# A residual layer norm over a dense 8192 x 8192 product: epilogue stages spread over more tiles, ScalarE makes the output rows, and the first 48 tiles are loaded in smaller parts

## The chip, the cores and the metric

The kernel runs on one core of a Trainium2 chip. The metric is the device time of one execution in microseconds (us), as the median of several runs. TensorE (PE) does the matrix products, VectorE (DVE) and ScalarE (ACT) the elementwise work, GpSimd (POOL) a little of it, and SyncE (SP) issues nearly all DMA transfers.

## The reference

```python
def _layernorm(x, axis=-1, eps=1e-05):
    m = jnp.mean(x, axis=axis, keepdims=True)
    v = jnp.var(x, axis=axis, keepdims=True)
    return (x - m) / jnp.sqrt(v + eps)

def _L0_gnn_ref(input, A, W):
    return A @ (input * W)

def reference(x, adj, L0_gnn_W):          # x 8192x128, adj 8192x8192, W 128, all float32
    return _layernorm(x + _L0_gnn_ref(x, adj, L0_gnn_W), axis=-1)
```

The adjacency matrix is 268 MB and is read once; everything else is small beside it.

## The kernel before

**Tiles.** The host lays `adj` out as 256 tiles of 1 MB: 16 groups of 512 output rows, each with 16 tiles `k` of 512 columns of `adj`. A tile is 128 partitions x 4 chunks x 512. The tile order is `tile_at`: the first six groups are interleaved (tiles 0 to 95 visit group 0 to 5 for `k` = 0, then for `k` = 1, and so on), the other ten follow one by one, 16 tiles each.

**Precision.** Each fp32 tile is split in two: ScalarE rounds it to `a_hi` (L341), VectorE subtracts to get the rest, `a_lo` (L420). TensorE then makes three products for each of the four chunks, x_hi*a_hi (L539 or L590), x_lo*a_hi (L546), x_hi*a_lo (L554 or L596): 12 matmuls of 512 columns for a tile, summed in a PSUM bank of the group (transposed: features on partitions, rows along the free dimension).

**Rings.** `raw` holds 8 tiles, `a_hi` and `a_lo` three each. SP loads tile t when VectorE has made the low part of tile t-8 (L269). ScalarE splits tile t when VectorE is done with t-3 and TensorE has used its high part (L336, L337). VectorE needs the products of t-3 (L417).

**Pieces.** Tiles 0 to 3 (`FINE`) come from an array `head` in quarters of 256 KB; tiles 4 to 31 (`HALVED` = 28) come in halves; the rest whole. While a tile is "paced" (the first 32) ScalarE splits it in quarters, TensorE works chunk by chunk, and its low products run three chunks behind.

**Epilogue of a group.** `epilogue_from(g)` gives a tile from which the stages count: 95, 105, ... 225 for g = 0 to 13 and 239 for g = 14. After the split of tile `epilogue_from(g) + n`, each engine runs the stages with that n, in its own program order:
- n = 3, VectorE `weigh` (L434): yT = sums * W + residual.
- n = 4, ScalarE `split_planes` (L350): yT as two 16-bit planes.
- n = 5 + 8, SP `turn` (L291): a DMA transpose of the planes. SP is eight tiles ahead of the splits.
- n = 14, ScalarE `join_planes` (L356): back to 32 bits in `z`, rows on partitions.
- n = 15 and 16, VectorE `statistics` (L449) and, at 16, `variance` (L454, L456).
- n = 17, ScalarE `take_root` (L363). n = 18, VectorE `refine` (L467 to L476: reciprocal and one Newton step). n = 19, VectorE `rows` (L485): four 128 x 128 instructions (z - mean) * rstd into `o_sb`.
- n = 28, SP `store` (L284) of the group. `rows` of group g first waits until the stores of all groups before it have landed (L483, `rows_stored`).

For group 14 TensorE does the transpose itself (`ON_PE`), and its stages from n = 14 on come eight tiles sooner (`SOONER`). Group 15 ends the kernel: its last three tiles are multiplied in two halves of 256 rows (`last_products`), so that the epilogue of the first half runs beside the second half's matmuls; its last 128 rows are made by ScalarE (`last_row`). `APART` = 10: epilogues of neighbouring groups start 10 tiles apart.

**Order on the queues.** Each engine is strictly in program order. All loads, the transposes and all stores but two go through SP's one DMA queue, in the order of SP's loop over tiles. A store whose n = 28 lies past tile 255 is issued behind that loop (L313 to L315).

Of the kernel before, what the change touches and what calls it, by code (L numbers as in the profile page):

```python
# [31 lines left out]

FINE = 4


HALVED = 28
LAG = 3
# [14 lines left out]
WEIGH_AFTER = 3  # L52
PLANES_AFTER = 4
TURN_AFTER = 4
DMA_TURN_AFTER = 5 + RAW

SOONER = 8
JOIN_AFTER = 14
STATS_AFTER = 15
ROOT_AFTER = 17  # L60
NORM_AFTER = 18
STORE_AFTER = 28

# [9 lines left out]
def resnorm_program(nc, x, head, adj, w, ident, xT, out):  # L73
# [8 lines left out]
    F //= CHUNKS  # L82
    TILES = FINE + adj.shape[0]
    GROUPS = TILES // TPG
    BLOCKS = ROWS // P
    assert F == P and GROUPS == TPG and CHUNKS * F == ROWS
    assert FINE <= min(FIRST, RAW) and (FINE + HALVED) % RAW == 0 and FIRST < BANKS

    PACED = FINE + HALVED
    assert LAG < CHUNKS  # L90
# [22 lines left out]
    def parts(n):  # L113
        return [slice(i * CHUNKS // n, (i + 1) * CHUNKS // n) for i in range(n)]

    def pieces(t):

        return parts(CHUNKS if t < FINE else 2 if t < PACED else 1)

    def high_pieces(t):  # L120

        return parts(CHUNKS if t < PACED else 1)

    def made(t, i=None):

        done = sum(len(pieces(u)) for u in range(min(t, PACED))) + max(t - FINE - HALVED, 0)
        return done + (len(pieces(t)) if i is None else i + 1)

    def high_made(t, chunks):

        done = sum(len(high_pieces(u)) for u in range(min(t, PACED))) + max(t - FINE - HALVED, 0)
        return done + (chunks.stop if t < PACED else 1)

# [16 lines left out]
    with ExitStack() as ctx:  # L150
# [25 lines left out]
        rstd0 = sb("rstd0", [P, BLOCKS], align=32)  # L176
        newton = sb("newton", [P, BLOCKS], align=32)
        rstd = sb("rstd", [P, BLOCKS], align=32)
        neg_mean = sb("neg_mean", [P, 1], align=32)
# [20 lines left out]
        res_loaded = [sem(f"res_loaded{i}") for i in range(RESID)]  # L200
        first_loaded = [[sem(f"first_loaded{t}_{c}") for c in range(CHUNKS)] for t in range(FINE)]
        half_loaded = [[sem(f"half_loaded{s}_{h}") for h in range(2)] for s in range(RAW)]
# [26 lines left out]
        newton_made = sem("newton_made")  # L229
        rstd_made = sem("rstd_made")  # L230
        rows_made = sem("rows_made")
        rows_stored = sem("rows_stored")

        CONSTS = 2 * 16

        def piece_landed(t, i):

            if t < FINE:
                return first_loaded[t][i], 16
            if t < PACED:  # L240
                return half_loaded[t % RAW][i], 16 * (t // RAW + (0 if t % RAW < FINE else 1))
            return tile_loaded[t % RAW], 16 * ((t - FINE - HALVED) // RAW + 1)

# [15 lines left out]
        def _(sp):  # L259
# [7 lines left out]
            def load(t):  # L267
                if t >= RAW:
                    sp.wait_ge(lo_made, made(t - RAW))  # L269
                for i, cs in enumerate(pieces(t)):  # L270
                    landed, _ = piece_landed(t, i)
                    if t >= FINE:
                        sp.dma_start(raw[:, t % RAW, cs], adj[t - FINE, :, cs]).then_inc(landed, 16)
                    elif (t, i) != (0, 0):
                        sp.dma_start(raw[:, t, i], head[t, i]).then_inc(landed, 16)  # L275

# [5 lines left out]
            def store(g, b0, b1):  # L282
                sp.wait_ge(rows_made, g * BLOCKS + b1)
                sp.dma_start(out[g, :, b0:b1], o_sb[:, b0:b1]).then_inc(rows_stored, 16)  # L284
# [37 lines left out]
        def _(act):  # L322
# [7 lines left out]
            def split_tile(t):  # L330


                if t >= TILES - 2:
                    act.wait_ge(tile_used, (GROUPS - 1) * TPG + 2 * CHUNKS)
                elif t >= HI:
                    act.wait_ge(lo_made, made(t - HI))  # L336
                    act.wait_ge(hi_used, t - HI + 1)  # L337
                for i, cs in enumerate(high_pieces(t)):
                    landed, count = piece_landed(t, i * len(pieces(t)) // len(high_pieces(t)))
# [18 lines left out]
            def take_root(g, b0, b1):  # L358
                act.wait_ge(moments_made, g * BLOCKS + b1)

                if g and b0 == 0:
                    act.wait_ge(rstd_made, g)
                act.activation(root[:, b0:b1], moments[:, b0:b1, 1], ACT.Sqrt, bias=eps[:, 0:1])\  # L363
                   .then_inc(root_made, 1)

            def last_row():

                g, b = GROUPS - 1, LAST_BLOCK
                act.wait_ge(neg_mean_made, 1)
# [8 lines left out]
            act.dma_start(raw[:, 0, 0], head[0, 0]).then_inc(first_loaded[0][0], 16)  # L378

# [4 lines left out]
            for t in range(TILES):  # L384
# [27 lines left out]
        def _(vec):  # L412
# [50 lines left out]
            def refine(g, b0, b1):  # L463
# [10 lines left out]
                   .then_inc(newton_made, 1)  # L474
                vec.wait_ge(newton_made, 2 * u + 2)
                vec.scalar_tensor_tensor(out=rstd[:, b0:b1], in0=newton[:, b0:b1], scalar=1.5,  # L476
                                         in1=rstd0[:, b0:b1], op0=ALU.add, op1=ALU.mult)\
                   .then_inc(rstd_made, 1)

            def rows(g, b0, b1):  # L480
                vec.wait_ge(rstd_made, unit(g, b0) + 1)
                if g:
                    vec.wait_ge(rows_stored, 16 * g)  # L483
                for b in range(b0, b1):
                    vec.tensor_scalar(o_sb[:, b], z_of(g, b), moments[:, b, 0:1], rstd[:, b:b + 1],  # L485
                                      ALU.subtract, ALU.mult).then_inc(rows_made, 1)

            vec.memset(x_lo[:, TPG - 1].bitcast(F32), 0.0).then_inc(zeros_made, 1)  # L488
            vec.memset(eps[:, :], EPS).then_inc(eps_made, 1)
            for t in range(TILES):  # L490
# [22 lines left out]
            refine(*first)  # L513
            rows(*first)
            join(*second)
# [7 lines left out]

            rows(GROUPS - 1, BLOCKS // 2, BLOCKS - 1)

# [160 lines left out]
```

## Time and profile before

| | us |
|---|---|
| median of 3 runs (719.34 to 719.83) | 719.49 |
| the profiled execution | 719.39 |
| its span, first to last instruction | 717.6 |

The profiled execution is 0.1 us from the median, and 1.8 us of it lie around the span. A profile's page gives the busy time of each engine, then 40 equal slices of the span with the busy share of each engine and of the DMA engines. Behind the page, the trace answers narrower questions: groups of instructions by line with the mean time of one, who waited for whom, busy time by stretch, the instructions in order of time, and for a line its issues with the time to landing. Because matmuls are pipelined, a TensorE that is "99% busy" may still be waiting now and then; the count of matmuls in a stretch shows it better.

### The profile page before, as it was taken

How to read it: one execution, taken by the hardware profiler on the slowest of the kernel's cores; microseconds unless marked ns; L12 is line 12 of the kernel's file. 1: busy time of each engine (PE TensorE's matmuls, PEld its weight loads, DVE VectorE, ACT ScalarE, POOL GpSimd, SP SyncE). 2: the span in 40 equal slices, each digit the busy share in tenths (PEclk: the TensorE clock that was granted, in tenths of full speed). 3: DMA queues.
4: the chain of work that ended last, by engine and by line, in shares of the span. 5: the costliest groups of instructions: out<-in, count | busy, mean ns of one | idle time of the engine just before them, and what ended most of it. 6: DMA issues, size and time to landing. Idle time of an engine off the chain costs nothing.

```text
span 717.6 us, 8318 instructions
## 1 busy us (share of the span) xinstructions
PE 709.8 (99%) x3126; PEld 579.3 (81%) x3126; DVE 643.3 (90%) x593; ACT 540.6 (75%) x418; POOL 40.4 (6%) x20
## 2 busy tenths in 40 slices
PE   8999999999999999999999999999999999999997
PEld 6888888888888888888888878888878788788886
DVE  6899988988888888798988988988988989989997
ACT  6899977777777767777786787777777777778772
POOL 0111111111221100000000000000000000000000
PEclk9999999999999999999999999999999999999999
DMA  9999999999999999999999999999999999999990
GB/s 330 418 420 418 420 426 424 424 427 425 429 424 424 427 427 395 410 388 424 417 358 425 385 385 429 382 392 419 389 422 389 390 422 384 389 429 390 422 391 15
DMA packets 65080, 285.30 MB, mean 398 GB/s; under 512 B 20496, under 2 KB 21264, under 8 KB 36368
## 3 DMA queue, kind: packets, MB, share of 16 engines
q1 hardware_dynamic: 64752, 284.45, 99.5%
q8 instruction: 24, 0.39, 0.2%
q10 hardware_dynamic: 288, 0.33, 0.1%
q14 instruction: 16, 0.13, 0.0%
HBM read 276.89 MB, written 4.19 MB: 392 GB/s over the span
## 4 chain that ended last, share of the span: by engine, by line
PE 97%; SPq 1%; DMA 1%; DVE 0%; ACT 0%; issue 0%; ACTq 0%
PE sums L546 31%; PE sums L596 29%; PE sums L590 28%; PE sums L554 4%; PE sums L539 4%; DMA raw<-adj_l 1%; SPq L275 1%; PE sums L616 0%; PE sums L610 0%; PE sums L607 0%; SPq L265 0%; PE turned L631 0%; ACT a_hi L341 0%; DVE stats L449 0%; DVE yT L443 0%
## 5 line engine op out<-in xcount | busy, mean ns | idle before, releaser
L420 DVE TENSOR_TENSOR a_lo<-raw,a_hi 128x2048 fp32r<-128x2048 f32 (+2 forms) x294 | 585.7, 2026 | 65.7 <-ACT a_hi L341 63.5
L341 ACT ACTIVATE a_hi<-raw 128x2048 fp32r<-128x2048 f32 (+1 forms) x350 | 492.6, 1441 | 105.7 <-PE sums L546 71.9
L546 PE MATMUL sums<-a_hi,x_lo 128*128 128x512 f32 x1012 | 286.0, 389 | 0.0
L596 PE MATMUL sums<-a_lo,x_hi 128*128 128x512 f32 x884 | 240.3, 394 | 0.0
L590 PE MATMUL sums<-a_hi,x_hi 128*128 128x512 f32 x884 | 236.6, 389 | 0.0
L546 PEld LDWEIGHTS sums<-a_hi,x_lo 128*128 128x128 f32 x1012 | 190.0, 188 | 39.4
L596 PEld LDWEIGHTS sums<-a_lo,x_hi 128*128 128x128 f32 x884 | 163.4, 188 | 42.1 <-DVE a_lo L420 9.8
L590 PEld LDWEIGHTS sums<-a_hi,x_hi 128*128 128x128 f32 x884 | 165.9, 188 | 34.9
L539 PE MATMUL sums<-a_hi,x_hi 128*128 128x512 f32 x128 | 50.5, 394 | 1.4 <-ACT a_hi L341 1.3
L409 POOL TENSOR_TENSOR x_lo<-x_sb,x_hi 128x512 fp32r<-128x512 f32 x16 | 40.2, 2512 | 206.5 <-ACT x_hi L328 206.5
L554 PE MATMUL sums<-a_lo,x_hi 128*128 128x512 f32 x128 | 49.5, 391 | 0.0
L363 ACT ACTIVATE root<-moments,eps 128x4 f32<-128x4 f32 (+1 forms) x17 | 5.1, 297 | 40.4 <-DVE moments L454 40.4
L350 ACT ACTIVATE planes<-yT 128x1024 uint16<-128x1024 uint16 x14 | 14.8, 1059 | 25.7 <-DVE yT L434 25.7
L539 PEld LDWEIGHTS sums<-a_hi,x_hi 128*128 128x128 f32 x128 | 24.1, 188 | 8.6 <-ACT a_hi L341 2.4
L554 PEld LDWEIGHTS sums<-a_lo,x_hi 128*128 128x128 f32 x128 | 24.0, 188 | 5.5 <-DVE a_lo L420 0.4
L356 ACT ACTIVATE z<-turned_planes 128x1024 uint16<-128x1024 uint16 x14 | 19.1, 1365 | 0.0
L485 DVE TENSOR_SCALAR o_sb<-z,moments,rstd 128x128 f32<-128x128 f32 x56 | 15.5, 340 | 0.0
L449 DVE BATCH_NORM_STATS2 stats<-z 128x6 f32<-128x128 f32 x56 | 13.4, 280 | 0.0
L434 DVE SCALAR_TENSOR_TENSOR yT<-sums,w_sb,x_res 128x512 f32<-128x512 f32 x16 | 11.9, 742 | 0.0
L328 ACT ACTIVATE x_hi<-x_sb 128x512 fp32r<-128x512 f32 (+1 forms) x16 | 9.7, 607 | 0.0
L454 DVE BATCH_NORM_AGGREGATE moments<-stats 128x2 f32<-128x6 f32 x64 | 6.0, 151 | 0.0
L531 PE MATMUL sums<-x_lo 128*128 128x512 f32 x10 | 4.2, 575 | 1.5 <-DVE x_lo L488 1.5
(47 smaller groups left out, 58.3 us busy)
## 6 DMA issues: line engine op xcount, KB each, us to landing
raw<-adj_l SPq DMA_DIRECT2D x224, 1024.0 KB, 11.5
raw<-adj_l SPq DMA_DIRECT2D x56, 512.0 KB, 14.6
x_res<-xT_l SPq DMA_DIRECT2D x16, 256.0 KB, 10.9
raw<-head_l SPq DMA_DIRECT2D x15, 256.0 KB, 5.3
x_sb<-x_l SPq DMA_DIRECT2D x15, 256.0 KB, 15.2
out_l<-o_sb SPq DMA_DIRECT2D x15, 256.0 KB, 10.8
raw<-head_l ACTq DMA_DIRECT2D x1, 256.0 KB, 3.4
turned_planes<-planes SPq DMA_TRANSPOSE x14, 10.2
```

The costliest lines, as they stand in the source:

```text
L341: act.activation(hi_of(t, cs), raw[:, t % RAW, cs], ACT.Copy).then_inc(hi_made, 1)
L350: act.activation(planes[:, :, :], halves_of(yT), ACT.Copy).then_inc(planes_made, 1)
L356: act.activation(halves_of(z), turned_planes[:, :, :], ACT.Copy).then_inc(z_made, 1)
L409: pool.tensor_tensor(x_lo[:, k], x_sb[:, k % XRING], x_hi[:, k].bitcast(F32), ALU.subtract).then_inc(x_lo_made, 1)
L420: vec.tensor_tensor(lo_of(t, cs), raw[:, t % RAW, cs], hi_of(t, cs).bitcast(F32), ALU.subtract).then_inc(lo_made, 1)
L449: vec.bn_stats(stats[:, b], z_of(g, b)).then_inc(stats_made, 1)
L485: vec.tensor_scalar(o_sb[:, b], z_of(g, b), moments[:, b, 0:1], rstd[:, b:b + 1], ALU.subtract, ALU.mult).then_inc(rows_made, 1)
L539: pe.matmul(sums[:, g % BANKS], x_hi[:, k, c * F:(c + 1) * F], hi_of(t, c), start=(k == 0 and c == 0), stop=False)
L546: mm = pe.matmul(sums[:, g % BANKS], x_lo[:, k, c * F:(c + 1) * F], hi_of(t, c), start=False, stop=False)
L554: mm = pe.matmul(sums[:, g % BANKS], x_hi[:, k, c * F:(c + 1) * F], lo_of(t, c), start=False, stop=False)
L590: pe.matmul(sums[:, bank], x_hi[:, k, c * F:(c + 1) * F], hi_of(t, c), start=(k == 0 and c == 0), stop=False)
L596: mm = pe.matmul(sums[:, bank], x_hi[:, k, c * F:(c + 1) * F], lo_of(t, c), start=False, stop=(t == final and c == CHUNKS - 1))
```

## The change

1. Epilogue stages move: planes n = 4 to 5, the DMA transpose 5+8 to 6+8, statistics 15 to 16 (and 17), variance at 18, root 17 to 20, refinement 18 to 21, rows to 23, the store 28 to 33.
2. For groups 0 to 14 the output rows are made by ScalarE (`activation` Identity with scale = rstd and bias = shift), where shift = -mean * rstd is one new 128 x 4 instruction on VectorE after `refine`. Group 15 keeps VectorE's rows (`end_rows`).
3. The head of the matrix: tiles 0 to 15 are loaded in quarters, 16 to 47 in halves (before: 0 to 3 and 4 to 31), so the paced stretch is 48 tiles long. VectorE still splits tiles 4 to 47 in halves.

```diff
+QUARTERS = 16
+HALVED = 32
 FINE = 4
-HALVED = 28
-PLANES_AFTER = 4
+PLANES_AFTER = 5
 TURN_AFTER = 4
-DMA_TURN_AFTER = 5 + RAW
+DMA_TURN_AFTER = 6 + RAW
 SOONER = 8
 JOIN_AFTER = 14
-STATS_AFTER = 15
-ROOT_AFTER = 17
-NORM_AFTER = 18
-STORE_AFTER = 28
+STATS_AFTER = 16
+VARIANCE_AFTER = 18
+ROOT_AFTER = 20
+NORM_AFTER = 21
+ROWS_AFTER = 23
+STORE_AFTER = 33
...
-    TILES = FINE + adj.shape[0]
+    TILES = QUARTERS + adj.shape[0]
-    PACED = FINE + HALVED
+    PACED = QUARTERS + HALVED
...
+    def loads(t):
+
+        return parts(CHUNKS if t < QUARTERS else 2 if t < PACED else 1)
+
...
+            def rows(g):
+                act.wait_ge(shift_made, g + 1)
+                if g:
+                    act.wait_ge(rows_stored, 16 * g)
+                for b in range(BLOCKS):
+                    act.activation(o_sb[:, b], z_of(g, b), ACT.Identity, bias=shift[:, b:b + 1],
+                                   scale=rstd[:, b:b + 1]).then_inc(rows_made, 1)
...
                 for done in turned_of(t, ROOT_AFTER):
                     take_root(*WHOLE[done])
+                for done in turned_of(t, ROWS_AFTER):
+                    rows(done)
...
+                if g and b0 == 0:
+                    vec.wait_ge(rows_made, g * BLOCKS)
                 vec.scalar_tensor_tensor(out=rstd[:, b0:b1], in0=newton[:, b0:b1], scalar=1.5,
                                          in1=rstd0[:, b0:b1], op0=ALU.add, op1=ALU.mult)\
                    .then_inc(rstd_made, 1)
 
-            def rows(g, b0, b1):
+            def shift_of(g):
+
+                vec.wait_ge(rstd_made, g + 1)
+                vec.scalar_tensor_tensor(out=shift[:, :], in0=moments[:, :, 0], scalar=-1.0, in1=rstd[:, :],
+                                         op0=ALU.mult, op1=ALU.mult).then_inc(shift_made, 1)
+
+            def end_rows(g, b0, b1):
...
                     statistics(done, BLOCKS // 2, BLOCKS)
+                for done in turned_of(t, VARIANCE_AFTER):
                     variance(*WHOLE[done])
                 for done in turned_of(t, NORM_AFTER):
                     refine(*WHOLE[done])
-                for done in turned_of(t, NORM_AFTER + 1):
-                    rows(*WHOLE[done])
+                    shift_of(done)
```

## Rows read from the trace of the kernel before

**Rows 1.** The page: busy us, share of the span, instructions of each engine.
```profile
PE 709.8 (99%) x3126; PEld 579.3 (81%) x3126; DVE 643.3 (90%) x593; ACT 540.6 (75%) x418; POOL 40.4 (6%) x20
```

**Rows 2.** Stretches of 30 us: busy time and count by engine, clock, DMA share, GB/s.
```profile
90.00:120.00 30.00, 30.00 (x134) 24.79 (x133) 25.36 (x13) 22.54 (x15) 5.91 (x2) 1.00 1.01 426
420.00:450.00 30.00, 30.00 (x132) 24.12 (x131) 27.84 (x35) 21.18 (x14) 0.00 (x0) 1.00 1.04 402
```

**Rows 3.** Instructions in order of time, one epilogue around tiles 159 and 160.
```profile
439.51 0.74 DVE L434 SCALAR_TENSOR_TENSOR yT<-sums,w_sb,x_res 128x512 f32<-128x512 f32 x1
440.29 1.06 ACT L350 ACTIVATE planes<-yT 128x1024 uint16<-128x1024 uint16 x1 [2.22 <-DVE yT L434]
444.48 2.29 DVE L420 TENSOR_TENSOR a_lo<-raw,a_hi 128x2048 fp32r<-128x2048 f32 x1 [2.02 <-ACT a_hi L341]
```

**Rows 4.** The same view, where tile 32 and tile 252 begin on TensorE.
```profile
95.43 1.07 PE L590 MATMUL sums<-a_hi,x_hi 128*128 128x512 f32 x4
98.15 1.07 PE L590 MATMUL sums<-a_hi,x_hi 128*128 128x512 f32 x4
...
700.21 1.07 PE L590 MATMUL sums<-a_hi,x_hi 128*128 128x512 f32 x4
```

**Rows 5.** Groups of instructions by line and form: busy us, mean ns, idle before.
```profile
L485 DVE TENSOR_SCALAR o_sb<-z,moments,rstd 128x128 f32<-128x128 f32 x56 | 15.5, 340 | 0.0
L476 DVE SCALAR_TENSOR_TENSOR rstd<-newton,rstd 128x4 f32<-128x4 f32 x15 | 2.4, 163 | 0.5
L374 ACT ACTIVATE o_sb<-centred,rstd 128x128 f32<-128x128 f32 x1 | 0.4, 402 | 0.5 <-DVE rstd L476 0.5
L370 ACT ACTIVATE centred<-sums,neg_mean 128x128 f32<-128x128 f32 x1 | 0.4, 367 | 0.0
```

**Rows 6.** Fourteen quarter loads of `head`: issues from 2.1 to 8.9 us, time to landing.
```profile
L275 SPq DMA_DIRECT2D raw<-head_l x14: 431/446/707, 2.1 to 8.9; - x14
...
DMA to landing us min/median/max: 4.5/5.3/6.1
```

**Rows 7.** The same for the first ten loads in halves.
```profile
L273 SPq DMA_DIRECT2D raw<-adj_l x10: 430/432/434, 9.9 to 14.1; - x10
...
DMA to landing us min/median/max: 7.7/11.2/14.7
```

**Rows 8.** The same for the whole tiles 244 to 248.
```profile
L273 SPq DMA_DIRECT2D raw<-adj_l x5: 327/328/328, 657.4 to 666.2; - x5
...
DMA to landing us min/median/max: 13.8/14.2/14.7
```

**Rows 9.** Single loads: tile 156, tile 166 ten tiles later, and tile 255.
```profile
L273 SPq DMA_DIRECT2D raw<-adj_l x1: 328/328/328, 411.9 to 411.9; - x1
...
DMA to landing us min/median/max: 11.1/11.1/11.1
...
L273 SPq DMA_DIRECT2D raw<-adj_l x1: 327/327/327, 439.6 to 439.6; - x1
...
DMA to landing us min/median/max: 11.5/11.5/11.5
...
L273 SPq DMA_DIRECT2D raw<-adj_l x1: 327/327/327, 685.6 to 685.6; - x1
...
DMA to landing us min/median/max: 13.8/13.8/13.8
```

**Rows 10.** In order of time: rows of group 14, splits of tile 255, what follows.
```profile
694.51 1.37 DVE L485 TENSOR_SCALAR o_sb<-turned,moments,rstd 128x128 f32<-128x128 f32 x4 [0.76 <-DMA out_l<-o_sb]
...
700.46 1.91 ACT L341 ACTIVATE x_lo<-raw 128x2048 fp32r<-128x2048 f32 x1
...
704.60 2.28 DVE L420 TENSOR_TENSOR x_lo<-raw,x_lo 128x2048 fp32r<-128x2048 f32 x1
...
706.93 0.74 PE L616 MATMUL sums<-x_lo,x_hi 128*128 128x256 f32 x4
```

**Rows 11.** Busy time and granted clock from 714 us, behind the last matmuls.
```profile
714.00:716.00 2.00, 0.00 (x0) 0.00 (x0) 1.17 (x7) 0.92 (x3) 0.00 (x0) 0.82 0.00 0
```

More of the change, by code:

```diff
@@ L86, in resnorm_program @@
     assert F == P and GROUPS == TPG and CHUNKS * F == ROWS
-    assert FINE <= min(FIRST, RAW) and (FINE + HALVED) % RAW == 0 and FIRST < BANKS
-    PACED = FINE + HALVED
+    assert FINE <= FIRST and QUARTERS % RAW == 0 and HALVED % RAW == 0 and FIRST < BANKS
+    PACED = QUARTERS + HALVED
     assert LAG < CHUNKS
@@ L124, in made @@
     def made(t, i=None):
-        done = sum(len(pieces(u)) for u in range(min(t, PACED))) + max(t - FINE - HALVED, 0)
+        done = sum(len(pieces(u)) for u in range(min(t, PACED))) + max(t - PACED, 0)
         return done + (len(pieces(t)) if i is None else i + 1)
     def high_made(t, chunks):
-        done = sum(len(high_pieces(u)) for u in range(min(t, PACED))) + max(t - FINE - HALVED, 0)
+        done = sum(len(high_pieces(u)) for u in range(min(t, PACED))) + max(t - PACED, 0)
         return done + (chunks.stop if t < PACED else 1)
@@ L177, in resnorm_program @@
         newton = sb("newton", [P, BLOCKS], align=32)
+        shift = sb("shift", [P, BLOCKS], align=32)
         rstd = sb("rstd", [P, BLOCKS], align=32)
@@ L200, in resnorm_program @@
         res_loaded = [sem(f"res_loaded{i}") for i in range(RESID)]
-        first_loaded = [[sem(f"first_loaded{t}_{c}") for c in range(CHUNKS)] for t in range(FINE)]
+        quarter_loaded = [[sem(f"quarter_loaded{s}_{c}") for c in range(CHUNKS)] for s in range(RAW)]
         half_loaded = [[sem(f"half_loaded{s}_{h}") for h in range(2)] for s in range(RAW)]
@@ L230, in resnorm_program @@
         rstd_made = sem("rstd_made")
+        shift_made = sem("shift_made")
         rows_made = sem("rows_made")
+        end_rows_made = sem("end_rows_made")
         rows_stored = sem("rows_stored")
@@ L236, in piece_landed @@
         def piece_landed(t, i):
-            if t < FINE:
-                return first_loaded[t][i], 16
+            if t < QUARTERS:
+                return quarter_loaded[t % RAW][i], 16 * (t // RAW + 1)
             if t < PACED:
-                return half_loaded[t % RAW][i], 16 * (t // RAW + (0 if t % RAW < FINE else 1))
-            return tile_loaded[t % RAW], 16 * ((t - FINE - HALVED) // RAW + 1)
+                return half_loaded[t % RAW][i], 16 * ((t - QUARTERS) // RAW + 1)
+            return tile_loaded[t % RAW], 16 * ((t - PACED) // RAW + 1)
         def hi_of(t, chunks):
@@ L269, in load @@
                     sp.wait_ge(lo_made, made(t - RAW))
-                for i, cs in enumerate(pieces(t)):
+                for i, cs in enumerate(loads(t)):
                     landed, _ = piece_landed(t, i)
-                    if t >= FINE:
-                        sp.dma_start(raw[:, t % RAW, cs], adj[t - FINE, :, cs]).then_inc(landed, 16)
+                    if t >= QUARTERS:
+                        sp.dma_start(raw[:, t % RAW, cs], adj[t - QUARTERS, :, cs]).then_inc(landed, 16)
                     elif (t, i) != (0, 0):
-                        sp.dma_start(raw[:, t, i], head[t, i]).then_inc(landed, 16)
+                        sp.dma_start(raw[:, t % RAW, i], head[t, i]).then_inc(landed, 16)
             def load_residual(g):
@@ L282, in store @@
             def store(g, b0, b1):
-                sp.wait_ge(rows_made, g * BLOCKS + b1)
+                if g < GROUPS - 1:
+                    sp.wait_ge(rows_made, g * BLOCKS + b1)
+                else:
+                    sp.wait_ge(end_rows_made, b1)
                 sp.dma_start(out[g, :, b0:b1], o_sb[:, b0:b1]).then_inc(rows_stored, 16)
@@ L338, in split_tile @@
                 for i, cs in enumerate(high_pieces(t)):
-                    landed, count = piece_landed(t, i * len(pieces(t)) // len(high_pieces(t)))
+                    landed, count = piece_landed(t, i * len(loads(t)) // len(high_pieces(t)))
                     act.wait_ge(landed, count)
@@ L376, in last_row @@
                 act.dma_start(out[g, :, b:b + 1], o_sb[:, b:b + 1]).then_inc(rows_stored, 16)
-            act.dma_start(raw[:, 0, 0], head[0, 0]).then_inc(first_loaded[0][0], 16)
+            act.dma_start(raw[:, 0, 0], head[0, 0]).then_inc(quarter_loaded[0][0], 16)
             act.activation(root[0:1, 0:1], nc.const_aps.tensor(1.0, (1, 1), F32), ACT.Sqrt)
@@ L478, in refine @@
                    .then_inc(rstd_made, 1)
-            def rows(g, b0, b1):
+            def shift_of(g):
[3 more added lines that the diff above has]
+            def end_rows(g, b0, b1):
                 vec.wait_ge(rstd_made, unit(g, b0) + 1)
-                if g:
-                    vec.wait_ge(rows_stored, 16 * g)
+                vec.wait_ge(rows_stored, 16 * g)
                 for b in range(b0, b1):
                     vec.tensor_scalar(o_sb[:, b], z_of(g, b), moments[:, b, 0:1], rstd[:, b:b + 1],
-                                      ALU.subtract, ALU.mult).then_inc(rows_made, 1)
+                                      ALU.subtract, ALU.mult).then_inc(end_rows_made, 1)
             vec.memset(x_lo[:, TPG - 1].bitcast(F32), 0.0).then_inc(zeros_made, 1)
@@ L513, in _ @@
             refine(*first)
-            rows(*first)
+            end_rows(*first)
             join(*second)
@@ L522, in _ @@
             refine(*second)
-            rows(GROUPS - 1, BLOCKS // 2, BLOCKS - 1)
+            end_rows(GROUPS - 1, BLOCKS // 2, BLOCKS - 1)
         @block.tensor
@@ L671 @@
                .reshape(P, tiles, CHUNKS * f),
-        "head_l": np.stack([adj_t[g, k].transpose(1, 0, 2) for g, k in order[:FINE]]),
-        "adj_l": np.stack([adj_t[g, k] for g, k in order[FINE:]]),
+        "head_l": np.stack([adj_t[g, k].transpose(1, 0, 2) for g, k in order[:QUARTERS]]),
+        "adj_l": np.stack([adj_t[g, k] for g, k in order[QUARTERS:]]),
         "w_l": np.asarray(L0_gnn_W).reshape(f, 1),
```

## The prediction

> **What bounds the kernel now.** I read the page first. TensorE is busy for 709.8 of 717.6 us, and VectorE, at 643.3 us, is next [rows 1]. That is only a suspicion, so the second view was the span cut into stretches of 30 us. Before the epilogues TensorE does 134 matmuls in 30 us, and amid them 132 [rows 2]. The order of time gives the full pace: tile 32 starts at 95.43 and tile 33 at 98.15 us, so 2.72 us for a tile. From tile 32 to tile 252 there are 220 tiles, 598.4 us at that pace, but tile 252 starts at 700.21, which is 604.8 us after tile 32 [rows 4]. TensorE has lost 6.4 us.
>
> The third view, one epilogue in order of time, shows where. VectorE weighs at 439.51, directly behind its split. ScalarE has been waiting 2.22 us for that result, makes the planes at 440.29, and splits its next tile only behind them. So VectorE then stands idle for 2.02 us and starts its next split at 444.48 [rows 3]. The idle time plus its own epilogue work makes VectorE late, and TensorE with it. So far the case for the change looks good.
>
> The fourth view is the DMA one, and it changes the picture. The DMA engines are shown at a share of 1.01 before the epilogues and 1.04 amid them [rows 2]: they are never free. Tile 156 is issued at 411.9 and lands 11.1 us later, at 423.0; tile 166 at 439.6 + 11.5 = 451.1 [rows 9]. Ten tiles of an epilogue cycle (with one transpose, one residual load, one store) thus take the DMA engines 28.1 us, and TensorE's pace would need only 27.2. The time to landing grows, 11.1 to 11.5 and to 13.8 at tile 255 [rows 9], because the queue gets longer. The loads are losing ground against the splits in every cycle. The queue is served in order and never empty, so the instant at which tile 255 lands, 685.6 + 13.8 = 699.4 us [rows 9], is the sum of all DMA work before it. No engine that gets faster can bring it forward.
>
> **The change part by part.**
>
> *Stages further apart.* In each cycle ScalarE's wait of 2.22 us and VectorE's idle 2.02 us [rows 3] go: the planes are now taken one tile after the weighing, the root two tiles after the variance. This costs no instruction. The transpose is issued one tile later and so lands behind tile n = 14 instead of 13. ScalarE splits that tile for 1.9 us [rows 10] before it wants the transpose for the join, so the join should find it there; if it doesn't, ScalarE's slack takes the wait, and past that slack every us goes to the next split. I price this part at up to 6.4 us of TensorE time regained [rows 4].
>
> *Rows to ScalarE.* VectorE loses 4 x 0.340 us and gains one 128 x 4 instruction of 0.163 us for each group [rows 5], 1.2 us off. ScalarE gains four instructions. No row has ScalarE reading scale and bias both from SBUF; the nearest are 0.367 us with a bias and 0.402 us with a scale [rows 5]. From below I take VectorE's 0.34, from above 0.44 (0.402 plus the 0.035 between the two); I use 0.40, 1.6 us a group. ScalarE is busy for 21.2 us of 30 [rows 2], so in the middle of the kernel this hides.
> The Trainium skill speaks against moving this: "ScalarE: Activation LUTs", Rules for kernel authors, wants adds and multiplies on VectorE, not on ScalarE. The rows for 128 x 128 fp32 differ by only 0.03 to 0.06 us. Worked out from that page's What ACT_TABLE_LOAD costs, such an instruction with two pointer operands would be an estimated 0.48 us, about 0.39 back to back; the sum would be the same within 0.1 us.
>
> *Smaller loads.* Fourteen quarters land from 6.6 to 15.0 us, 13 gaps of 0.646 us, so 2.58 us a tile [rows 6]. Ten halves land from 17.6 to 28.8, 9 gaps of 1.244, so 2.49 a tile [rows 7]. Whole tiles land from 671.2 to 680.9, 4 gaps, 2.43 each [rows 8]. Twelve tiles go from halves to quarters, 12 x 0.09 = 1.1 us; sixteen go from whole to halves, 16 x 0.06 = 1.0 us. All of it is DMA work ahead of tile 255, so from there everything lands 2.0 us later. The rows are rounded to 0.1 us, which moves this sum by up to 1 us either way: 1.0 to 3.0. On the other side TensorE gets its first part of tile 4 sooner, by 0.6 us (a quarter takes 0.65 us where a half takes 1.24 [rows 6, 7]), which is worth nothing if TensorE is not the bound at the end.
> The Trainium skill states the same direction in "DMA: Bandwidth & Descriptors", Bandwidth: transfers of 1 MB or more come near the peak, smaller ones fall short (78% at 1 MB against 97% at 16 MB). By that table quarters of 256 KB would lose far more than 6%; here they are queued without gaps, and the rows show 6%.
>
> *The end, where it is decided.* Here two shifts meet.
> - The store of group 13 was in SP's loop at tile 225 + 28 = 253. Now it is 225 + 33 = 258, past the last tile, so it goes behind the load of tile 255 in the queue.
> - Group 14's rows were on VectorE after tile 239 + 19 - 8 = 250. Now they are on ScalarE after tile 239 + 23 - 8 = 254, ahead of the split of tile 255. And they wait for the landing of group 13's store; the old ones did as well, 0.76 us [rows 10].
> So on ScalarE the split of tile 255 is queued behind four rows, which are queued behind a store, which is queued behind the load of tile 255. The work ahead of that store's landing is what lay ahead of tile 255's landing before, plus the 2.0 us: 699.4 + 2.0 = 701.4. Rows until 701.4 + 1.6 = 703.0; semaphores 0.1; the split takes 1.91, until 705.0; VectorE's 2.28, until 707.3; TensorE's low products of tile 255 start at 707.4. Before they started at 706.93 [rows 10], 10.7 us before the end of the span. Nothing behind that point is changed in kind, so the end moves by +0.45 us.
> TensorE itself would be there sooner. It can start a tile about 2.6 us after its landing (split 1.9, then VectorE's 2.3 [rows 10], less the eight high products that go first, 8 x 2.72 / 12 = 1.8 us [rows 4], plus hand-overs 0.2). Tile 244 lands at 671.2 [rows 8]; in the new order it has no store of group 12 ahead of it (248 instead of 243), but 2.0 us more load: 672.5. With 2.6 and eight tiles of 2.72 us TensorE starts tile 252 at 696.9 at the earliest, and some 0.5 us later where an epilogue stage delays a split; then the low products of tile 255 could start at about 704. It waits there for over 3 us. So of the 6.4 us regained (and the 0.6 at the start), DMA work takes about half, and the rows ahead of the last split take the rest.
>
> **The sum.** 717.6 + 0.45 = 718.05 us of span; the profiled execution took 1.8 us more than its span, and lay 0.1 us below the median: 719.8 us. With DMA cost 1.0 to 3.0 and rows of 1.4 to 1.8 us it is 718.6 to 721.0.
>
> **The rivals.**
> 1. *TensorE is the bound* and gets back all it lost: 719.4 - 6.4 - 0.6 = 712.4 us. For it: TensorE's busy share and the idle times of rows 3. Against it: the DMA share, and time to landing that grows. It would need landings that come sooner, and they would have to come from a queue that is never empty. 4%.
> 2. *The last split doesn't wait for the store*: ScalarE's rows of group 14 overlap with the arrival of tile 255, or the store lands early. Then tile 255, landing at about 700.8, gives 700.8 + 0.1 + 1.9 + 2.3 + 0.1 = 705.2 for the low products instead of 706.93: 1.7 us faster, 717.7 us. Against it: program order on ScalarE and queue order on SP. 9%.
> 3. *The clock falls* (slower): TensorE, early, waits from about 704 to 707.4 with only the eight high products of tile 255 in it (256 columns each, half of 2.72 / 12, so 0.9 us [rows 4]). In the old trace the granted clock is 1.00 nearly throughout and 0.82 on average between 714 and 716 us, where TensorE has nothing to do [rows 11]. If it falls to its lower level of 1.2 GHz before 707.4, the 4 + 36 matmuls of 256 columns that remain take up to twice their 4.5 us: 722 to 724.3 us. It decides once the wait is as idle as the stretch behind the last matmuls; the work inside it speaks against that, so 12%. "TensorE: Matmul & The Clock Gate" of the Trainium skill, Loop structure matters more than you think, also has long waits between bursts bring TensorE to half rate.
> 4. *The stages don't relieve VectorE*: one wait takes another's place, the 6.4 us stay lost. TensorE would then reach the low products of tile 255 at its old 706.9 or just below, still not after 707.4: the same 719.8, inside the forecast.
> 5. *Small pieces cost more* (slower by over 0.2%): from a DMA cost of 3.0 us on, 721 us and more. 8%.
>
> **How the numbers follow.** A measurement of this kernel can tell about 0.2%, 1.4 us, from no change. The forecast with rival 4 holds 67%: 719.8, own range 718.6 to 721.0, nearly all within 0.2%. Faster: rivals 1 and 2, some of whose cases stay within 0.2%, 12%. Slower: rivals 3 and 5 and the forecast's upper edge, 22%. Same: 66%. The range reaches down to rival 2 and up to the milder half of rival 3: 717.5 to 722.2, and leaves out rival 1 and the upper half of rival 3.
>
> **What the new profile would show.** Right: ScalarE's long waits for the weighing and VectorE's idle 2 us are gone; TensorE's pace amid the early epilogues is 2.72 us a tile; from about tile 200 on ScalarE's splits wait for landings; tile 255 lands near 700.8, group 13's store near 701.4; ScalarE's rows of group 14 wait for that store, and the split of tile 255 starts at about 703.1; TensorE stands over 2 us between 703 and 707. Wrong: tile 255 lands before 699, or its split starts before 701.5 (faster), or the granted clock is below 1.00 before 712 (slower). If ScalarE's rows take much more than 1.6 us for four, the end moves by the difference one to one.

## The result, and the profile after

| | before | after |
|---|---|---|
| median of 14 runs each, on the same chip | 719.77 (718.92 to 721.22) | 718.36 (717.69 to 719.94) |
| ratio, 95% interval | | 0.9979 (0.9971 to 0.9987) |
| the profiled execution and its span | 719.39, 717.6 | 718.36, 716.6 |

The change makes the kernel 1.4 us faster, 0.2%. The forecast was +0.45 us of span; the profiled execution shows -1.0.

The page of the kernel after: the span, busy time by engine (against [rows 1]), and by engine the chain of work that ended last.

```profile
span 716.6 us, 8454 instructions
...
PE 706.0 (99%) x3126; PEld 581.1 (81%) x3126; DVE 637.8 (89%) x564; ACT 573.1 (80%) x526; POOL 37.0 (5%) x20
...
PE 74%; DMA 13%; DVE 4%; SPq 4%; ACT 3%; issue 2%; ACTq 0%; DVEq 0%
```

VectorE lost 5.5 us and 29 instructions, ScalarE gained 32.5 us and 108 instructions. Before, the page's chain was 97% TensorE and 1% DMA; now 13% is DMA.

The stretches of [rows 2], kernel after:

```profile
90.00:120.00 30.00, 30.00 (x134) 24.83 (x133) 27.73 (x24) 27.10 (x49) 3.67 (x2) 1.00 1.03 419
420.00:450.00 30.00, 30.00 (x134) 24.82 (x134) 27.92 (x29) 24.64 (x19) 0.00 (x0) 1.00 1.03 406
```

Amid the epilogues TensorE now does 134 matmuls in 30 us, where it did 132. One epilogue in order of time shows why (against [rows 3]):

```profile
434.36 1.64 ACT L384 ACTIVATE o_sb<-z,shift,rstd 128x128 f32<-128x128 f32 x4
...
436.77 0.75 DVE L457 SCALAR_TENSOR_TENSOR yT<-sums,w_sb,x_res 128x512 f32<-128x512 f32 x1
...
437.91 2.29 DVE L443 TENSOR_TENSOR a_lo<-raw,a_hi 128x2048 fp32r<-128x2048 f32 x1 [0.39 <-ACT a_hi L354]
...
440.72 1.05 ACT L363 ACTIVATE planes<-yT 128x1024 uint16<-128x1024 uint16 x1
...
440.93 2.29 DVE L443 TENSOR_TENSOR a_lo<-raw,a_hi 128x2048 fp32r<-128x2048 f32 x1 [0.72 <-ACT a_hi L354]
```

The planes start 3.2 us after the weighing has ended and wait for nothing; VectorE's idle times beside them are 0.39 and 0.72 us, not 2.02. The view of waits from 160 to 716 us (engine, line, releaser: us in total, times, longest) says the same for the whole kernel. Before:

```profile
ACT root L363 <- DVE moments L454: 40.4, 17, 7.3
ACT planes L350 <- DVE yT L434: 25.7, 14, 2.2
PEld sums L596 <- DVE a_lo L420: 9.8, 32, 0.4
```

After:

```profile
ACT a_hi L354 <- DMA raw<-adj_l: 29.8, 47, 2.0
ACT root L376 <- DVE moments L477: 9.0, 2, 5.1
PEld sums L627 <- DVE a_lo L443: 2.0, 4, 0.7
```

The planes' wait is gone, the root's is small, TensorE waits for VectorE four times instead of 32. In their place ScalarE's splits wait 47 times for a landing, which the same view of the kernel before doesn't have once. The engines have caught up with the queue.

ScalarE's rows in the groups by form: range of the duration in ns, and start times.

```profile
L384 ACT ACTIVATE o_sb<-z,shift,rstd x56: 474/482/487, 325.6 to 684.0; 128x128 f32<-128x128 f32 x56
```

Each takes 482 ns by itself and overlaps with the next: four in 1.64 us, as shown above.

The queue. Tile 115 (its load is issued at 298.2), tile 255 (683.6) and the store of group 13 (684.5), kernel after, with the time to landing:

```profile
L283 SPq DMA_DIRECT2D raw<-adj_l x1: 328/328/328, 298.2 to 298.2; - x1
...
DMA to landing us min/median/max: 9.7/9.7/9.7
...
L283 SPq DMA_DIRECT2D raw<-adj_l x1: 328/328/328, 683.6 to 683.6; - x1
...
DMA to landing us min/median/max: 15.8/15.8/15.8
...
L297 SPq DMA_DIRECT2D out_l<-o_sb x1: 343/343/343, 684.5 to 684.5; - x1
...
DMA to landing us min/median/max: 15.6/15.6/15.6
```

Tile 115, kernel before:

```profile
L273 SPq DMA_DIRECT2D raw<-adj_l x1: 328/328/328, 297.7 to 297.7; - x1
...
DMA to landing us min/median/max: 8.1/8.1/8.1
```

So tile 115 lands 2.0 us later than before (307.84 against 305.84, read to 0.01 us), tile 255 at 699.4 as before [rows 9], and the store of group 13 behind it at 700.05.

The end in order of time (against [rows 10]), kernel after:

```profile
700.14 1.50 ACT L384 ACTIVATE o_sb<-turned,shift,rstd 128x128 f32<-128x128 f32 x4 [1.17 <-DMA out_l<-o_sb]
...
701.52 1.92 ACT L354 ACTIVATE x_lo<-raw 128x2048 fp32r<-128x2048 f32 x1
...
703.47 2.29 DVE L443 TENSOR_TENSOR x_lo<-raw,x_lo 128x2048 fp32r<-128x2048 f32 x1 [1.64 <-ACT x_lo L354]
...
703.49 0.74 PE L638 MATMUL sums<-x_lo,x_hi 128*128 128x256 f32 x4 [0.86 <-ACT x_lo L354]
...
705.82 0.73 PE L647 MATMUL sums<-x_lo,x_hi 128*128 128x256 f32 x4 [1.10 <-DVE x_lo L443]
```

ScalarE waits 1.17 us for the store, makes the rows, and only then splits tile 255, which has lain there since 699.4. VectorE is idle for 1.64 us, TensorE for 0.86 and 1.10. The low products start at 705.82 instead of 706.93, and 10.7 us later the span ends.

### The profile page after: what moved, and what is told of

It is laid out like the page before. It is cut to its first block, busy times and chain, and to the rows that moved or that the text cites. A ratio compares the mean times of both kernels' runs of the same rounds, so it can differ in the third digit from the quotient of the medians.

```text
span 716.6 us, 8454 instructions
## 1 busy us (share of the span) xinstructions
PE 706.0 (99%) x3126; PEld 581.1 (81%) x3126; DVE 637.8 (89%) x564; ACT 573.1 (80%) x526; POOL 37.0 (5%) x20
## 4 chain that ended last, share of the span: by engine, by line
PE 74%; DMA 13%; DVE 4%; SPq 4%; ACT 3%; issue 2%; ACTq 0%; DVEq 0%
PE sums L577 25%; PE sums L621 18%; PE sums L627 18%; DMA raw<-adj_l 10%; PE sums L570 6%; PE sums L585 6%; SPq L304 4%; DVE a_lo L443 3%; DMA out_l<-o_sb 2%; ACT a_hi L354 2%; DMA raw<-head_l 1%; ACT o_sb L384 0%; DVE x_lo L443 0%; PE sums L647 0%; ACT x_lo L354 0%
## 5 line engine op out<-in xcount | busy, mean ns | idle before, releaser
L443 DVE TENSOR_TENSOR a_lo<-raw,a_hi 128x2048 fp32r<-128x2048 f32 (+2 forms) x310 | 592.2, 1935 | 68.6 <-ACT a_hi L354 65.8
L354 ACT ACTIVATE a_hi<-raw 128x2048 fp32r<-128x2048 f32 (+1 forms) x398 | 506.2, 1295 | 127.9 <-PE sums L577 65.9
L577 PE MATMUL sums<-a_hi,x_lo 128*128 128x512 f32 x1012 | 293.8, 389 | 0.0
L627 PE MATMUL sums<-a_lo,x_hi 128*128 128x512 f32 x820 | 219.7, 390 | 0.4 <-DVE a_lo L443 0.4
L621 PE MATMUL sums<-a_hi,x_hi 128*128 128x512 f32 x820 | 219.5, 389 | 0.0
L627 PEld LDWEIGHTS sums<-a_lo,x_hi 128*128 128x128 f32 x820 | 153.6, 188 | 33.7 <-DVE a_lo L443 2.0
L570 PE MATMUL sums<-a_hi,x_hi 128*128 128x512 f32 x192 | 75.7, 394 | 1.5 <-ACT a_hi L354 1.4
L585 PE MATMUL sums<-a_lo,x_hi 128*128 128x512 f32 x192 | 74.4, 390 | 0.0
L432 POOL TENSOR_TENSOR x_lo<-x_sb,x_hi 128x512 fp32r<-128x512 f32 x16 | 36.8, 2300 | 210.4 <-ACT x_hi L341 210.4
L585 PEld LDWEIGHTS sums<-a_lo,x_hi 128*128 128x128 f32 x192 | 36.0, 188 | 8.0 <-DVE a_lo L443 0.4
L384 ACT ACTIVATE o_sb<-z,shift,rstd 128x128 f32<-128x128 f32 x56 | 22.9, 482 | 0.0
```

The source lines that it names most:

```text
L384: act.activation(o_sb[:, b], z_of(g, b), ACT.Identity, bias=shift[:, b:b + 1], scale=rstd[:, b:b + 1]).then_inc(rows_made, 1)
L432: pool.tensor_tensor(x_lo[:, k], x_sb[:, k % XRING], x_hi[:, k].bitcast(F32), ALU.subtract).then_inc(x_lo_made, 1)
L443: vec.tensor_tensor(lo_of(t, cs), raw[:, t % RAW, cs], hi_of(t, cs).bitcast(F32), ALU.subtract).then_inc(lo_made, 1)
L570: pe.matmul(sums[:, g % BANKS], x_hi[:, k, c * F:(c + 1) * F], hi_of(t, c), start=(k == 0 and c == 0), stop=False)
L577: mm = pe.matmul(sums[:, g % BANKS], x_lo[:, k, c * F:(c + 1) * F], hi_of(t, c), start=False, stop=False)
L585: mm = pe.matmul(sums[:, g % BANKS], x_hi[:, k, c * F:(c + 1) * F], lo_of(t, c), start=False, stop=False)
```

## The experiments

Times are medians, with the number of runs. The ratio is to the kernel before on the same chip. The last four columns are instants of each profiled execution: landings of tile 115, tile 255 and the store of group 13, and the start of the low products of tile 255 on TensorE.

| kernel | time | ratio (95%) | 115 | 255 | store | low |
|---|---|---|---|---|---|---|
| before | 719.77 (14) | 1 | 305.8 | 699.4 | 694.4 | 706.93 |
| after | 718.36 (14) | 0.9979 (0.9971-0.9987) | 307.8 | 699.4 | 700.1 | 705.82 |
| e1 after, old pieces | 717.48 (9) | 0.9971 (0.9961-0.9981) | 305.8 | 698.2 | 698.8 | 704.60 |
| e2 before, new pieces | 720.87 (11) | 1.0008 (0.9998-1.0018) | 307.6 | 700.9 | 695.8 | 708.33 |
| e3 after, rows behind last split | 716.48 (5) | 0.9958 (0.9944-0.9972) | 307.9 | 699.8 | 700.5 | 704.51 |
| e4 = e1 + e3 | 715.50 (5) | 0.9945 (0.9932-0.9957) | 306.3 | 698.5 | 699.2 | 703.15 |
| e5 after, 1 MB more to load | 721.39 (8) | 1.0026 (1.0015-1.0036) | 307.5 | 701.9 | 702.5 | 708.31 |
| e6 before, 1 MB more to load | 723.27 (5) | 1.0051 (1.0033-1.0069) | 306.3 | 703.1 | 698.3 | 710.79 |
| e7 after, two output buffers | 716.84 (5) | 0.9954 (0.9940-0.9967) | 307.6 | 699.1 | 699.8 | 704.27 |
| e8 after, rows on VectorE | 718.66 (11) | 0.9983 (0.9975-0.9992) | 307.3 | 699.5 | 700.2 | 705.63 |
| e9 after, 48 quarters | 721.32 (10) | 1.0017 (1.0007-1.0027) | 310.3 | 702.2 | 702.9 | 708.68 |
| e10 = e4, fewer halves | 715.50 (5) | 0.9934 (0.9921-0.9946) | 305.5 | 698.6 | 699.2 | 703.19 |

**How far an instant repeats.** Both kernels were profiled a second time.

> The kernel before, unchanged, as a second profiled execution. In the first one tile 95 landed at 253.88, tile 115 at 305.84 and tile 255 at 699.41 us. If the DMA work is fixed and served without gaps, the three come back within 0.3 us. If its service scatters from execution to execution by about as much as the prediction missed (1.4 us between tile 115 and tile 255), tile 255 lands 1 us or more from 699.4 while tile 115 stays.

> The changed kernel, unchanged, as a second profiled execution. In the first one tile 115 landed at 307.84 (2.00 us later than before), tile 255 at 699.39 (level with before; 0.65 us of that is the store of group 13, which left its place ahead of it). If the stages of the new order make the DMA work of an epilogue cycle cheaper, tile 255 lands at 699.4 again, within 0.3 us. If the difference was chance, it lands anywhere from 699.4 to 700.8.

Measured: 719.27 and 718.19 us. Tile 115 lands at 305.55 and 307.60, tile 255 at 699.28 and 699.18, the store of group 13 at 694.28 and 699.84. In these two pairs instants repeat within 0.3 us, and the difference at tile 115 is 2.0 us both times. Over all traces they spread more: up to tile 115 five of them load the same old pieces, and it lands at 305.5 to 306.3; seven load the new ones, and it lands at 307.3 to 307.9. The means are 306.0 and 307.6, which is 1.7 us apart. So a difference of single traces is good to some 0.5 us and not better.

**The pieces undone, and alone.** e1 is the kernel after with

```diff
-QUARTERS = 16
-HALVED = 32
+QUARTERS = 4
+HALVED = 28
...
```

and the semaphore counts that go with these numbers.

> The changed kernel with the old pieces (tiles 0 to 3 in quarters, 4 to 31 in halves). If the small pieces cost DMA work that is carried to the end, tile 115 lands 2.0 us earlier than with them, the store of group 13 0.7 to 2.0 us earlier than its 700.05, and the time is 0.7 to 2.0 us below that of the changed kernel: 716.4 to 717.7, ratio to the kernel before 0.995 to 0.997. If the small pieces only matter at the start, where TensorE waits for tile 4, the time is that of the changed kernel or above it: 718.4 or more, ratio 0.998 or more. If the cost exists but is swallowed by the epilogue cycles, tile 115 lands 2 us earlier and tile 255 doesn't.

e2 is the kernel before with `QUARTERS = 16` and `HALVED = 32`, and the loads by them:

```diff
+    def loads(t):
+        return parts(CHUNKS if t < QUARTERS else 2 if t < PACED else 1)
...
-                for i, cs in enumerate(pieces(t)):
+                for i, cs in enumerate(loads(t)):
```

> The kernel before with the new pieces (16 tiles in quarters, 32 in halves), old stages, VectorE's rows. In the old order VectorE makes TensorE late, and tile 244 lands over 4 us before TensorE needs it, so 2 us more of DMA work is hidden: the time moves by no more than +0.5 us (TensorE ran 0.4 us later than before from tile 49 on in the changed kernel, too). Tile 115 lands 2.0 us later than before, tile 255 too if the service is even (701.4). If the pieces help by themselves, it is 0.6 us faster or more. If the end follows the landing of tile 255 even here, it is 1.5 to 2 us slower.

The end of e1:

```profile
698.92 1.50 ACT L387 ACTIVATE o_sb<-turned,shift,rstd 128x128 f32<-128x128 f32 x4 [1.16 <-DMA out_l<-o_sb]
...
700.30 1.92 ACT L357 ACTIVATE x_lo<-raw 128x2048 fp32r<-128x2048 f32 x1
...
704.60 0.74 PE L650 MATMUL sums<-x_lo,x_hi 128*128 128x256 f32 x4 [1.10 <-DVE x_lo L446]
```

Without the small pieces everything at the end is 1.22 us earlier, with the same waits: 700.14 - 698.92, and 705.82 - 704.60. At tile 115 the difference is 2.0 us (305.81). Added to the old kernel the pieces cost 1.8 us at tile 115 (307.64) and 1.45 at tile 255 (700.86 against 699.41). Over all traces they cost 1.7 us at tile 115, near the forecast 2.0. At the end it is less: group 13's store lands at 700.07 on the mean of five traces of the new order with the new pieces, and at 699.02 on the mean of e1 and e4, 1.05 us apart. The medians on one chip agree: e3 against e4 is 0.98 us, e2 against the kernel before 1.07. So at the end the pieces cost 1.0 to 1.45 us. The rest of the change, which e1 shows alone, is worth 0.29% (0.19 to 0.39).

**The rows of group 14 behind the last split.** In e3:

```diff
                 for done in turned_of(t, ROWS_AFTER):
-                    rows(done)
+                    if t != TILES - 2:
+                        rows(done)
+                if t == TILES - 1:
+                    rows(GROUPS - 2)
```

> The changed kernel, with group 14's four rows on ScalarE behind the split of tile 255 instead of ahead of it. If ScalarE's rows, held by the landing of group 13's store, hold the last split, that split starts at about 699.5 us instead of 701.5, VectorE's at 701.9 instead of 703.5, and the low products of tile 255 at 704.2 instead of 705.8: 1.6 us faster than the changed kernel, 716.7, ratio to the kernel before 0.9957. If the end hangs on something else (TensorE's own pace, the store itself), the time stays at 718.3.

> Both at once: old pieces, and group 14's rows behind the last split. The old pieces alone landed tile 255 1.2 us earlier. If the queue decides the end, the two add up: 1.2 + 1.6 = 2.8 us below the changed kernel, 715.5, ratio 0.994. If TensorE becomes the bound once the splits come in time, less than that: it then starts the low products of tile 255 without a wait.

The end of e3:

```profile
699.91 1.92 ACT L354 ACTIVATE x_lo<-raw 128x2048 fp32r<-128x2048 f32 x1 [0.53 <-DMA raw<-adj_l]
...
701.73 1.49 ACT L384 ACTIVATE o_sb<-turned,shift,rstd 128x128 f32<-128x128 f32 x4
...
704.51 0.74 PE L650 MATMUL sums<-x_lo,x_hi 128*128 128x256 f32 x4 [0.51 <-DVE x_lo L446]
```

Now the last split waits for nothing but its own tile, starts 1.61 us sooner, and the low products 1.31 us sooner; VectorE, which still has the split before to finish, takes the other 0.3. Store and rows ahead of that split do gate the end. In e4 both gains stand side by side, 705.82 - 703.15 = 2.67 us: it is 0.55% below the kernel before, and no version is faster but e10, which can't be told from it.

**Two output buffers.** e7 takes away what the rows wait for, and leaves their place:

```diff
-        o_sb = sb("o_sb", [P, BLOCKS, F])
-        rows_stored = sem("rows_stored")
+        o_sb = sb("o_sb", [P, 2, BLOCKS, F])
+        rows_stored = [sem(f"rows_stored{i}") for i in range(2)]
...
-                if g:
-                    act.wait_ge(rows_stored, 16 * g)
+                if g > 1:
+                    act.wait_ge(rows_stored[g % 2], 16 * (g // 2))
...
```

> The changed kernel with two output buffers, so that the rows of a group wait for the stores of two groups before and not of the last one. It separates the two things that hold the split of tile 255: the landing of group 13's store, and the rows themselves. Without the wait the rows of group 14 start at about 699.0 (1.17 us earlier), the last split at 700.5, VectorE's at 702.5, the low products at 704.75 instead of 705.8: 1.1 us faster, 717.2, ratio 0.9965. If the wait is only shown there and the rows' 1.5 us are all that counts, nothing changes: 718.3.

```profile
698.60 1.49 ACT L385 ACTIVATE o_sb<-turned,shift,rstd 128x128 f32<-128x128 f32 x4
...
699.97 1.92 ACT L355 ACTIVATE x_lo<-raw 128x2048 fp32r<-128x2048 f32 x1
...
704.27 0.74 PE L648 MATMUL sums<-x_lo,x_hi 128*128 128x256 f32 x4 [0.97 <-DVE x_lo L444]
```

In these lines of e7's end the rows start while tile 255 is still arriving (it lands at 699.1), and the split follows them 0.85 us behind that landing. The low products start 1.55 us sooner than in the kernel after; 1.1 was expected. With e3 this shows the wait for the store as the costly part: without it the rows alone hold the split by no more than those 0.85 us.

**The queue under a dose.** e5 and e6 are the kernels after and before with four more loads of 256 KB into a buffer that nobody reads:

```diff
+DOSE = [120, 140, 160, 180]
...
+                if t in DOSE:
+                    if DOSE.index(t):
+                        sp.wait_ge(pad_loaded, 16 * DOSE.index(t))
+                    sp.dma_start(pad[:, :], xT[0]).then_inc(pad_loaded, 16)
```

> The changed kernel with four extra loads of 256 KB into an unused buffer, in SP's queue at tiles 120, 140, 160 and 180: 4 x 0.65 = 2.6 us more DMA work, long before the end, and no work for any other engine. If the queue's sum decides the end, tile 255 lands 2.6 us later (702.0) and the time is 2.6 us longer: 720.9. If the queue has slack that TensorE's pace hides, the time moves by less than 1 us.

> The kernel before with the same four loads. The prediction had its end on TensorE's lateness, with tile 244 landing 4.5 us before it matters: by that the time moves by under 0.5 us (719.5 to 720.3). The run with the new pieces speaks against it: there group 13's store landed 1.4 us later and the end came 1.5 us later. If VectorE's rows of group 14, which wait for that store, and the three splits behind them set the old kernel's end, it moves by nearly the whole dose, 2.4 us: 722.2.

Four quarters are 4 x 0.65 = 2.6 us of DMA work [rows 6]. In e5 tile 255 and the store land 2.5 us later and the low products start 2.49 us later: one to one. The profiled execution is 1.6 us longer than that, which is the clock (below). In e6 the store lands 3.85 us later, more than the dose; why was not tried. What e6 does tell is what its end follows:

```profile
698.36 1.37 DVE L493 TENSOR_SCALAR o_sb<-turned,moments,rstd 128x128 f32<-128x128 f32 x4 [2.86 <-DMA out_l<-o_sb]
699.64 6.69 DVE L428 TENSOR_TENSOR a_lo<-raw,a_hi 128x2048 fp32r<-128x2048 f32 x3
...
710.79 0.74 PE L624 MATMUL sums<-x_lo,x_hi 128*128 128x256 f32 x4 [0.52 <-DVE x_lo L428]
```

From the rows to the low products it is 12.43 us. In e2, whose store also lands later, 708.33 - 695.89 = 12.44; in the kernel before, 706.93 - 694.51 = 12.42 [rows 10]. The old end hung on the landing of group 13's store as well, over VectorE: rows, then five splits back to back.

**Rows back on VectorE, stages as in the new kernel.** e8 makes the rows of groups 0 to 14 on VectorE again, at n = 23:

```diff
-                    shift_of(done)
+                for done in turned_of(t, ROWS_AFTER):
+                    mid_rows(done)
...
-                for done in turned_of(t, ROWS_AFTER):
-                    rows(done)
...
```

> The changed kernel with the rows of groups 0 to 14 made by VectorE again, at the same tiles (n = 23), and no shift instruction. If the DMA queue bounds the middle of the kernel, VectorE's 1.2 us more in each cycle cost nothing there, and tile 255 lands at 699.4 as before. At the end the rows (4 x 0.40 us) stand between VectorE's low parts of tiles 254 and 255: 701.85 + 1.6, then 2.3, so the low products start at about 705.8, the same: 718.3, ratio 0.998. If moving the rows to ScalarE is what relieves TensorE, this is slower by several us.

The end of e8:

```profile
702.02 1.36 DVE L501 TENSOR_SCALAR o_sb<-turned,moments,rstd 128x128 f32<-128x128 f32 x4
703.30 2.28 DVE L431 TENSOR_TENSOR x_lo<-raw,x_lo 128x2048 fp32r<-128x2048 f32 x1
...
705.63 0.74 PE L640 MATMUL sums<-x_lo,x_hi 128*128 128x256 f32 x4 [1.78 <-DVE x_lo L431]
```

The rows now stand ahead of VectorE's last split instead of ScalarE's, and the end comes at the same time within 0.2 us. The chain is another one: the store has landed at 700.17, 1.85 us before the rows start, and what holds them is VectorE's own split of tile 254. That two such chains end together is chance. The ratios (0.9983 and 0.9979) can't be told apart. Part 2 of the change, by itself, gave nothing that can be measured. What was gained is left to the stage distances and the store's place.

**More and fewer small pieces.** e9 is the kernel after with `QUARTERS = 48` and `HALVED = 0`, e10 is e4 with `HALVED = 20`.

> The changed kernel with all 48 paced tiles loaded in quarters, 16 in quarters and 32 in halves otherwise: 32 x 0.09 = 2.9 us more DMA work at the start. Tile 115 lands 2.9 us later (310.7). The pieces of the changed kernel cost 2.0 us at tile 115, and 1.2 us were left of it at the end. If all of this dose is carried, group 13's store lands at 702.9 and the time is 721.1; if 60% of it, 701.8 and 720.0. TensorE's wait ahead of the last low products is no longer than before, but it may meet the clock: in the run with the dose the granted clock fell in such a wait, and the end came 1.6 us later for it.

> The fastest so far (old pieces, group 14's rows behind the last split, 715.5 us) with 20 instead of 28 tiles in halves: 8 x 0.06 = 0.5 us less DMA work. TensorE may start some tiles from 24 on 0.2 us later, but at the end it is the queue that counts: 715.0, ratio 0.9938. If TensorE's own pace is the bound by now, 715.5 or 0.2 above it.

In e9 32 tiles go from halves to quarters, 32 x 0.09 = 2.9 us by [rows 6, 7]. Tile 115 lands 2.4 us later than in the kernel after, the store 2.86 us later, the low products start 2.86 us later: carried in full. e10, with eight tiles more in one piece, should have had 0.5 us; store and end are those of e4 (699.24 and 699.20). That small a dose isn't seen.

## Why the prediction was wrong, step by step

The mechanism of the new end was right, the size of one term was not, and so the sign came out on the other side. What made the old end was also read wrongly, which moved no number.

- **The queue is never free and served in order; it sets the end.** Right. e5 and e9 carry their doses to the end one to one, and the landings that ScalarE's splits wait for are there from about tile 200 on.
- **Stages further apart regain TensorE's 6.4 us.** Right in the middle: tile 252 starts at 696.50 instead of 700.21 [rows 4], the forecast's bound being 696.9. It waits at the end, as forecast, and of 3.7 us 1.1 are left. Rival 4 is false by the view of waits, rival 1 by TensorE's waits of 0.86 and 1.10 us at the end. The 0.6 us of an early start never came: TensorE starts tile 49 at 142.16 us, before at 141.72. What holds it was not tried; the end doesn't depend on it.
- **ScalarE's rows.** Forecast 1.6 us for four; 1.64 from SBUF, and the one that counts, from PSUM, 1.50. The estimate by "ScalarE: Activation LUTs", What ACT_TABLE_LOAD costs, of the Trainium skill was 0.48 us for one with two pointer operands: the trace agrees, 482 ns on the mean.
- **Chain behind the store.** Forecast 6.0 us from the landing (701.4) to the low products (707.4), measured 5.77 (700.05 to 705.82). Right, 0.23 us long; from there to the end it is 10.7 us in both kernels. e3, e4 and e7 take the chain apart and get what it says.
- **The step that failed: "DMA work of small pieces, +2.0, all carried to the end", so the store lands at 699.4 + 2.0 = 701.4.** It landed at 700.05, and tile 255, by the same step at 700.8, at 699.4. Two things are in the missing 1.35 us. The pieces cost 1.7 us at tile 115 on the mean, where 2.0 was worked out, but at the end only 1.2 (after against e1), 1.3 (store of e3 at 700.48, of e4 at 699.20; 1.05 on the mean of all traces) and 1.45 (e2 in the old order). And the same work in the new stage order ends sooner: without small pieces the queue is through at 698.84 and 699.20 (e1, e4), where the old order needed 699.41 and 699.28; that is 0.1 to 0.6 us, by two traces of each, and hardly more than they spread. With the new pieces it is 0.8 us (e2 at 700.86, the mean of the new order 700.07). The forecast took the sum of transfers as all that counts, and gave the order no term, without a reason. With the measured 1.2 in place of 2.0, and 0.6 off for the order, the prediction's own sum comes back to the measured 700.0 for the store; that splits the miss into its two parts and proves neither. The pieces alone don't cover it: with their lower bound of 1.0 us, and 1.4 for the rows, the forecast's sum is 718.6, and 718.36 was measured.
- **A flaw in the comparison.** The prediction set its 707.4 against an end that, it held, TensorE's lateness made. e2 and e6 show that end too on the store of group 13: 694.41 + 12.5 + 10.7 = 717.6. The new one is 700.05 + 5.8 + 10.7 = 716.6. The change makes the decisive landing 5.6 us later, since the store moved behind tile 255 in the queue, and the chain behind it 6.7 us shorter, since one split stands in it and not five. The wait of 0.76 us in [rows 10] was that landing, which the prediction has as a detail only.
- **Rival 2** named nearly the measured time (717.7), but by luck: the last split does wait for the store.
- **Rival 3, the clock,** happens in some executions (below), at 1.6 us, less than its 2.2 to 4.5. **Rival 5** is false: the pieces cost less, not more.

**Open.** Why the pieces' cost shrinks behind tile 115, and what the order gains. Both show in the time from the landing of tile 115 to that of the last of these transfers (tile 255 in the old order, the store of group 13 in the new one): 393.6 and 393.7 us in the two traces of the kernel before, 393.2 in e2, 393.0 and 392.9 in e1 and e4, and 392.2 to 392.8 in the five of the new order with the new pieces (e10 has 393.7). Where in the queue these 0.4 to 1.4 us are won isn't shown. In the kernel after, ten tiles take 28.0 to 28.3 us from one transpose's landing to the next, but 27.5 the first time and 27.4 from 461.1 to 488.5; in e1 such a short stretch runs from 403.0 to 430.4. The fetches of instructions (one packet queue of the page, 24 packets in all) don't explain it: a packet of that queue lies in the short stretch of the kernel after, and none in the one from 516.5 to 544.6, which took 28.1 us. e9, which carries its whole dose, speaks against a general slack that swallows small pieces.

## What to carry to other kernels

Look for the transfer whose landing gates the end, and add up what stands behind it on the engines: here moving one store five tiles and rows of one group four tiles decided more than the 6 us that TensorE had to regain. Beside a full queue a saving on the engines is worth only what the last landing lets through, and 3.7 us became 1.1. Put work that waits for a store behind the last split, or give it a second buffer: either brought the last products 1.3 to 1.6 us forward here.

## What the runs showed of the hardware

**The clock can fall after a stretch in which TensorE is only half busy.** Busy time by stretches of 2 us in e5 (PE, PEld, DVE, ACT, POOL, the granted clock, DMA share, GB/s):

```profile
704.00:706.00 2.00, 1.00 (x8) 0.59 (x6) 0.39 (x2) 1.93 (x2) 0.00 (x0) 1.00 0.34 131
706.00:708.00 2.00, 1.21 (x8) 1.00 (x8) 2.00 (x1) 0.00 (x0) 0.00 (x0) 1.00 0.00 0
708.00:710.00 2.00, 1.69 (x8) 1.69 (x9) 1.41 (x3) 0.00 (x0) 0.00 (x0) 0.63 0.00 0
710.00:712.00 2.00, 2.00 (x12) 2.00 (x11) 0.45 (x3) 0.00 (x0) 0.00 (x0) 0.52 0.00 0
```

The same view of the kernel after, whose wait ends 2.5 us earlier:

```profile
702.00:704.00 2.00, 1.14 (x8) 0.93 (x9) 0.53 (x1) 1.44 (x1) 0.00 (x0) 1.00 0.34 131
704.00:706.00 2.00, 0.90 (x7) 0.69 (x7) 2.00 (x2) 0.00 (x0) 0.00 (x0) 1.00 0.00 0
706.00:708.00 2.00, 2.00 (x18) 2.00 (x19) 1.15 (x4) 0.00 (x0) 0.00 (x0) 1.00 0.00 0
```

Behind nearly the same waits (0.84 and 1.11 us in e5, 0.86 and 1.10 after) the clock went to its lower level, 1.2 GHz, for most of 4 us in e5 and stayed at 2.4 GHz in the kernel after. From the low products to the end of the span it took 12.3 instead of 10.7 us, so the fall costs 1.6 us. In e9, with waits of 0.86 and 1.11 us, it fell as well, and took the same 12.3 us. Two of 14 runs of the kernel after have a mean clock of 0.996 instead of 0.998 or 0.999, and take 719.14 and 719.94 us, the longest of all. "TensorE: Matmul & The Clock Gate" of the Trainium skill, Loop structure matters more than you think, has long DMA waits between the matmuls bring the engine to half rate. Here the waits were of about 1 us with matmuls between them: e5 and e9 fell to half rate all the same, and the kernel after shows that such waits need not do it.

**Queued small loads cost little, and not the same everywhere.** Quarters and halves were priced from landings without gaps, at 2.0 us for all [rows 6, 7]. At tile 115 they cost 1.7 us on the mean, 400 us later 1.0 to 1.45.
